# GpSimd makes the wide product with B two steps ahead before it weighs the former step with C

## What was changed

In iteration k of GpSimd's program, the product with B for step k+2 is issued before the product of step k-1's odd state with C; before, it was issued behind it. No operation, wait or buffer is added or taken away. The wait of `inputs` for step k+2 is for the sums of step k-2 on TensorE (`turned`), as before.

```diff
             def body(b, first, last):
                 for k in range(STEPS):
-                    if k > 0 and k - 1 not in ODD_ON_DVE:
-                        weigh_odd(b, k - 1)
                     if k + B_LEAD < STEPS:
                         inputs(b, k + B_LEAD, first)
                     elif not last:
                         inputs(b + 1, k + B_LEAD - STEPS, False)
+                    if k > 0 and k - 1 not in ODD_ON_DVE:
+                        weigh_odd(b, k - 1)
                     for g, d in stage_at(LACK_AT, k, last):
                         make_lack(b + d, g)
```

## The computation

```python
deltaA = jnp.exp(jnp.einsum('bld,dn->bldn', delta, A))
deltaBu = jnp.einsum('bld,bln,bld->bldn', delta, B, u)
def step(h, inputs):
    dA_t, dBu_t, C_t = inputs
    h = h * dA_t + dBu_t
    y = jnp.einsum('bdn,bn->bd', h, C_t)
    return (h, y)
```

## Baseline

| what | value |
|---|---|
| time, median of 3 runs | 3230.36 us (3229.68 to 3234.75) |
| profiled execution, its own time | 3225.03 us |
| its span | 3223.2 us |
| granted TensorE clock, mean | 0.891 |
| busy: TensorE / VectorE / ScalarE / GpSimd | 2527.7 / 2067.4 / 1711.0 / 2068.8 us |

### Its profile

The page is one execution under the profiler, slowest core; times in us unless marked ns, Lnnn a source line. Parts: engine busy times, 40 slices in busy tenths (PEclk is TensorE's granted clock), DMA queues, the critical chain, the costliest instruction groups (busy, mean ns, idle before and its releaser), DMA issues. The chain is left out here.

```text
span 3223.2 us, 37962 instructions
## 1 busy us (share of the span) xinstructions
PE 2527.7 (78%) x10090; PEld 1544.6 (48%) x10091; DVE 2067.4 (64%) x2584; ACT 1711.0 (53%) x2717; POOL 2068.8 (64%) x888
## 2 busy tenths in 40 slices
PE   6678768777777777867876777667679999999887
PEld 2344444444444444444444444445345656665554
DVE  2698888888888898888888888873211111111555
ACT  4766776776785776686677677534001211111211
POOL 0997998997898898798799889950621111110333
PEclk9788889889898988988888988578889999999998
DMA  3453444444445445445444443526752222222443
GB/s 108 154 170 125 172 161 161 154 158 160 159 151 176 148 158 173 140 154 175 146 153 162 159 150 131 177 84 212 133 108 66 65 65 65 65 65 68 138 140 117
DMA packets 159247, 437.23 MB, mean 136 GB/s; under 512 B 29520, under 2 KB 29648, under 8 KB 157792
## 3 DMA queue, kind: packets, MB, share of 16 engines
q1 hardware_dynamic: 129984, 370.09, 35.2%
q0 software_dynamic: 12960, 35.73, 4.2%
q10 hardware_dynamic: 16128, 29.37, 2.5%
HBM read 396.77 MB, written 38.34 MB: 135 GB/s over the span
## 5 line engine op out<-in xcount | busy, mean ns | idle before, releaser
L824 DVE TENSOR_TENSOR_SCAN v<-ps,v 128x512 f32<-128x512 f32 x1024 | 1194.6, 1206 | 83.0 <-ACT ps L573 77.4
L408 POOL TENSOR_TENSOR v<-du,b_bc 128x2048 f32<-128x2048 f32 x256 | 1159.2, 4540 | 3.4 <-PE ps L721 3.3
L721 PE MATMUL ps<-ident,v 128*128 128x128 f32 x4096 | 631.9, 308 | 365.6 <-POOL v L416 211.0
L573 ACT ACTIVATE ps<-delta,a_neg 128x512 f32<-128x512 f32 x1024 | 690.0, 687 | 389.4 <-DVE v L824 386.3
L721 PEld LDWEIGHTS ps<-ident,v 128*128 128x128 f32 x4096 | 548.3, 160 | 555.0 <-POOL v L416 261.6
L692 PE MATMUL ps<-xn_t,w_in 128*128 128x512 f32 x1024 | 520.4, 657 | 74.6 <-ACT xn_t L524 27.7
L832 DVE TENSOR_TENSOR v<-v,ps 128x1024 f32<-128x1024 f32 x352 | 423.2, 1202 | 148.8 <-ACT ps L581 141.3
L1187 PE MATMUL moe_ps<-w,xt 128*128 (+1 forms) x1664 | 515.9, 464 | 1.9 <-ACT xt L1283 1.5
L416 POOL TENSOR_TENSOR v<-v,c_bc 128x1024 f32<-128x1024 f32 x160 | 377.0, 2356 | 133.4 <-DVE v L824 133.2
L1095 POOL DMA_INDIRECT xg<-x_dram,got x72 | 68.6, 953 | 500.1 <-PE moe_ps L1178 459.6
L1187 PEld LDWEIGHTS moe_ps<-w,xt 128*128 128x128 f32 x1664 | 311.3, 192 | 160.4 <-issue 7.5
(11 more groups left out here) (144 smaller groups left out, 2332.0 us busy)
## 6 DMA issues: line engine op xcount, KB each, us to landing
b_bc<-bc_rows_dram SPq DMA_DIRECT2D x256, 512.0 KB, 3.7
c_bc<-bc_rows_dram SPq DMA_DIRECT2D x256, 512.0 KB, 4.2
w_in<-w_in_dram SPq DMA_DIRECT2D x128, 256.0 KB, 3.6
y_rows_dram<-y ACTq DMA_DIRECT2D x72, 256.0 KB, 2.0
xg<-x_dram SPq DMA_DIRECT2D x64, 256.0 KB, 2.8
w<-w_dram SPq DMA_DIRECT2D x9, 1408.0 KB, 19.9
out_dram<-y ACTq DMA_DIRECT2D x40, 256.0 KB, 3.4
x_in<-x_dram SPq DMA_DIRECT2D x8, 1024.0 KB, 7.9
```

The costliest lines, as they stand in the source:

```text
L408: pool.tensor_tensor(v[:, k % RING_V], du[:, GW * g:GW * (g + 1)].unsqueeze(2).to_broadcast(each), b_bc[:, k % RING_BC].unsqueeze(1).to_br ...
L573: act.activation(da_ps[s % RING_DA][:], delta[:, blk], ACT.Exp, scale=a_neg[:, blk, state:state + 1]).then_inc(da_made, 1)
L721: return pe.matmul(y_ps[tt // 2][:, (tt % 2 * GW + j) * P:(tt % 2 * GW + j + 1) * P], src[:, tt * P:(tt + 1) * P], ident[:], is_transpose= ...
L824: dve.tensor_tensor_scan(h, da_ps[s % RING_DA][:], h, 0.0, ALU.mult, ALU.add).then_inc(scanned, 1)
```

## Timing with the edit

The edit cost 7.3% of the run time.

The changed kernel takes 3460.24 us (median of 4 runs, 3457.98 to 3473.91) against 3230.02 us before (4 runs): a ratio of 1.0735, 95% interval [1.0704, 1.0765]. That is 230 us slower, where 60 us were forecast, and outside the range. All engines do the same work in nearly the same busy time, for instance 2069.3 us on GpSimd against 2068.8. The extra time lies in the scan layer: GpSimd's last wide product starts at 2361.3 us, against 2133.4 us before.

What follows compares the result with a forecast made beforehand. GpSimd was taken as the limit: 246 us busy plus 24 and 11 us of waits, about 281 us a sequence. An estimated loss of 5 to 12 us a sequence, some 60 over eight, gave 3290 us, between 3205 and 3390.

Steps and rivals of the forecast that it cites:

- Slower: Sign forecast for the whole kernel: slower at chance 0.76, against 0.15 for faster and 0.09 for the same.
- the new wait on TensorE: GpSimd's wide product waits for TensorE to add up step k-2: twenty waits of 1.2 us, 24 us a sequence.
- 2.36 + 1.2 + 4.54 us a step: GpSimd's chain of a step in the scan layer: 8.1 us, against 7.8 us between wide products before.
- The length of a sequence: Scan layer: 275 us taken as about one sequence of 32 steps, with GpSimd busy for 246.07 us.
- Its sum for GpSimd: Scan layer, per sequence: 246 us busy, 24 us of new waits and 11 us for ScalarE's logarithm, about 281 us.
- the wait for ScalarE's logarithm: GpSimd's waits on ScalarE in the scan layer, counted as 11 us a sequence.
- its 18 and 11: GpSimd's waits per sequence: about 18 us for the scan before the product with C, 11 us for ScalarE's logarithm.
- the lateness for TensorE and for C's rows: Product with C ends some 4.5 us later, so waits of TensorE and ScalarE grow; no separate size given.
- The saved wait: GpSimd's scan wait before the product with C, about 18 us a sequence, partly removed; faster case 3200 us, chance 0.15.

## Review

### Why the prediction had the sign and not the size

**The main cause.** GpSimd's product with C for a step now ends one wide product, 4.5 us, later in its step, and three things hang on that end: TensorE's sum of the odd state with all matmuls queued behind it, the load of C's next rows, and the release of the slot that the next wide product writes. The changed kernel was 230 us slower (3460.24 against 3230.02 us), and the runs took the three away one after the other, each set against the kernel before as measured beside it. With C's rows no longer waiting for the product it was still 210 us slower (3431.76 against 3221.9 us); with the slot's release put ahead as well, 111 us (3333.02 against 3221.9); with TensorE no longer waiting for the product either, 37 us (3272.98 against 3235.89). Two latenesses were also made in the kernel before, its order untouched. Loading C's rows one wide product later cost 140 us (3361.76 against 3221.9 us). Adding up the odd states one wide product later cost 151 us (3386.87 against 3235.89 us); the slot is released later by this too, and GpSimd waited 108.9 us for TensorE, so the two links that hang on TensorE's sum are not told apart there. 140 and 151 us are together more than 230, so the costs overlap: a step held up by one link hides part of another.

TensorE's lower clock does not carry the loss. With C's rows and the slot both set free, the mean granted clock of TensorE in the scan layer was 0.86, against 0.87 before the change and 0.84 in the changed kernel, and 111 us were lost all the same.

**Slower, and the new wait on TensorE: right.** The prediction said that the wide product loses its cover and must wait for the transposes, 2.36 + 1.2 + 4.54 us a step. In plain steps the trace shows just that, 8.08 us from one wide product to the next. Without this wait (the slot reported free with the even state's sum) the kernel took 3357.74 us against 3221.9, a loss of 136 us, so 94 of the 230 us came back, where setting C's rows free alone gave back 20. The wait pushes the product with C later still, as that stands behind the wide product in GpSimd's program.

**The wait was undersized.** Forecast was 1.2 us, 24 us a sequence. Measured are 296.3 us in 157 waits, 1.89 us each and 37 us a sequence. Most are near one of two sizes, 1.23 and 2.11 us. In one of 2.11 us, eight transposes took 1.97 us after TensorE had stood idle for 5.84 us, and the granted clock in their 2 us was 0.50, the level of 1.2 GHz; eight in a stretch of clock 1.00, the level of 2.4 GHz, took 1.04 us in the kernel before. The Trainium skill ("TensorE: Matmul & The Clock Gate", Part 1: The HAM clock gate) states that the array runs at 1.2 GHz once idle and at 2.4 GHz once busy; the trace agrees with both levels. Nine waits were 3.4 to 6.5 us long, 48 us together; in one of 6.06 us the transposes stood behind eight other matmuls that took 5.27 us, as the prediction had named without a price.

**The length of a sequence was wrong.** The prediction took 275 us for one sequence. Before the change, GpSimd's first and last wide product start at 84.9 and 2133.4 us, so one of eight sequences takes 256 us, of which GpSimd is busy for 228 (1824.08 us between the two). Its sum for GpSimd, busy time with the new wait and the wait for ScalarE's logarithm, came to 281 us "with no slack left" and was set against the wrong length: with the right one, the same forecast gives 228 + 24 + 11 = 263 us for GpSimd against 256. That is again some 7 us a sequence and 60 us over eight, so this error did not make the miss. The prediction also spread the waits of a stretch of 1700 us over five and a half sequences, where 256 us gives 6.6; over the whole layer the wait for the scan was 133.2 / 8 = 17 us and the one for the logarithm 85.6 / 8 = 11 us, so its 18 and 11 came out near by luck. After the change a sequence takes 284 us, (2361.3 - 85.9) / 8: the wait on TensorE took 37 us and not 24, the wait for ScalarE's logarithm 142.0 / 8 = 18 us and not 11, and some 2 us are other waits.

**The step that failed: the lateness for TensorE and for C's rows was named and far undersized.** The prediction gave all of the loss 5 to 12 us a sequence, some 60 us over eight. Measured are 230 us, 29 us a sequence. With the slot set free, so that GpSimd's wait for TensorE was mostly gone and the lateness was left, 136 us were lost, 17 us a sequence. Late rows of C alone cost 140 us in the kernel before, the late sum 151 us. The prediction added up GpSimd's busy time and waits, and priced the lateness as a remainder, though the timeline had no room for it: in one step before the change, ScalarE already waited 1.35 us for C's rows and TensorE 4.13 us for the product. In the same place after, both waits are longer by a full wide product, 6.04 and 8.61 us. Over the layer ScalarE's wait for C's rows went from 47.9 to 304.9 us, TensorE's wait for the odd products from 211.0 to 550.5 us, and VectorE's wait for the transposes of y, which stand behind those sums, from 23.2 to 107.2 us.

**The saved wait came and brought no time.** GpSimd's wait for the scan fell from 133.2 to 9.8 us, more than the part that was forecast to go. It was saved by making the wide product earlier, and VectorE waits for no wide product in either trace, so no consumer gained by it. No run prices this saving by itself.

**Left open.** 37 us stay with all three links cut. Between GpSimd's first and last wide product only 20 us of them are found (2068.7 against 2048.5 us); some 7 us are a wait for the weights `w_out` that the edit puts ahead of the first step, and the rest lies behind the scan. In that kernel the last step of two groups in each sequence is still tied as in the changed kernel, GpSimd still waits 89.0 us for TensorE, and no run tells these apart from the wide product's place ahead of the softplus part. TensorE's late sum was not cut by itself in the changed order, and no run leaves C's rows late there with both other links cut.

### What to carry to other kernels

When an engine has two products to make in a step, ask who waits for each and how long it may wait, and not only how to keep the engine busy. Here the wide product had two steps of lead and nobody stood waiting for it, while the small one released a buffer of two, a slot of a ring of four and the head of TensorE's queue; it had to go first. A wait already seen on a consumer in the trace is the place where further lateness can arrive in full, as in the step shown, 4.5 us for 4.5 us. Over the layer TensorE's wait for the odd products grew by 339.5 us, some 2.1 us for each of the 160. And find the length of a stage from two like instructions before dividing totals by it.

### What the runs showed that was not expected

Lateness of the same product by the same 4.5 us costs nearly the same by either way, 140 us through the load of C's rows and 151 us through TensorE's sum with the slot's release behind it. Yet cutting the first alone in the changed kernel brings back only 20 us of 230. A cut can make a costly link look cheap, so the link has to be made alone in the kernel before, too.

An engine's late operand can also slow the consumer's own work. TensorE's transposes of v took 664.9 us after and 631.9 us before for the same 4096, and TensorE's mean granted clock in the scan layer was 0.84 against 0.87 (over the program 0.874 against 0.891). In the place where eight of them took 1.97 us and not 1.04, the lower clock stood behind a wait of 5.84 us; how many of the transposes that holds for was not counted.
